# Embedding lookup, two feature-crossing layers and a tower on one core: eight product steps in whole float32, the embedding splits and a few other parts moved

## What was changed

Eight of the steps of tile 0 (n = 0, 1, 2, 4, 5, 6, 8, 9) are listed in `WHOLE`. There the products aren't split: `main` does two float32 matmuls with unsplit weights `w0_sb`, straight from `prod`, and ACT's and DVE's passes fall away. The unsplit weights get a place of their own, so that they live until step 9. `SPLIT_AT` becomes a table over all steps: for tile 1 part 0 at n = 9 and parts 1 and 2 both at step 11; for tiles 2 and 3 the parts one step later than before, at n = 9, 10 and at step 11 of the tile ahead. In the second column `between` comes behind `main`. The dense inputs are rounded in tile 1 rather than tile 0; the first tower weights are rounded one step later in the tail; two more `keep_busy` matmuls stand after the first spread batch.

```diff
-SPLIT_AT = [8, 9, 10]
+SPLIT_AT = {9: [(1, 0)], 11: [(1, 1), (1, 2)], 25: [(2, 0)], 26: [(2, 1)], 27: [(2, 2)],
+            41: [(3, 0)], 42: [(3, 1)], 43: [(3, 2)]}
+WHOLE = [0, 1, 2, 4, 5, 6, 8, 9]
...
+def whole(tile, n):
+    return tile * SLOTS + n in WHOLE
+
+def halves(steps_done):
+    return steps_done - len([n for n in WHOLE if n < steps_done])
...
+        w0_sb = gram_flat[:, NA * WA:NA * WA + (CHUNKS + 1) * H]
...
             def main(tile, n):
...
                 if tile == 0 and n == 0:
+                    pe.wait_ge(w0_sum, 1)
+                if tile == 0 and n == 2:
                     pe.wait_ge(w0_ready, 1)
...
-                if s < LAST:
-                    pe.wait_ge(hi_done, count(tile, SLOTS, n + 1))
+                done = count(tile, SLOTS, n + 1)
+                if whole(tile, n):
+                    pe.wait_ge(mult_done, done)
+                    for a in range(2):
+                        k = 2 * s + a
+                        mm = nc.tensor.matmul(x1_ps[:, :], w0_sb[:, k * H:(k + 1) * H], prod[:, s, a, :],
+                                              start=(k == 0), stop=False)
+                    mm.then_inc(main_done, 1)
+                elif s < LAST:
+                    pe.wait_ge(hi_done, halves(done))
...
-                if s > 0:
-                    pe.wait_ge(lo_done, count(tile, SLOTS, n))
+                if s > 0 and not whole(tile, n - 1):
+                    pe.wait_ge(lo_done, halves(done - 1))
...
                         base_rows(tile, c + 1)
-                        between(tile, n)
+                        if c != 1:
+                            between(tile, n)
...
-                    if not turn:
+                    if not turn or c == 1:
                         between(tile, n)
...
             spread_batch(0)
+            keep_busy(1, 512, x1_ps)
+            keep_busy(1, 256, x1_ps)
             spread_batch(1)
...
             def products_hi(tile, n):
                 s = n % STEPS
+                if whole(tile, n):
+                    return
...
             def do_tile(tile):
...
-                    if n in SPLIT_AT and tile + 1 < TILES:
-                        split_emb(tile + 1, [SPLIT_AT.index(n)])
-                    if first and n == 6:
+                    for t, p in SPLIT_AT.get(tile * SLOTS + n, []):
+                        split_emb(t, [p])
+                    if tile == 1 and n == 2:
                         dense_high()
...
-                    if last and n == -3:
+                    if last and n == -2:
                         weights_high(0)
...
             def multiply(tile, n):
...
-                    dve.wait_ge(hi_done, count(tile, SLOTS, n - STEPS + 1))
+                    if whole(tile, n - STEPS):
+                        dve.wait_ge(main_done, count(tile, SLOTS, n - STEPS + 1))
+                    else:
+                        dve.wait_ge(hi_done, halves(count(tile, SLOTS, n - STEPS + 1)))
...
             def products_lo(tile, n):
                 s = n % STEPS
+                if whole(tile, n):
+                    return
...
             def do_tile(tile):
...
-                    if n in SPLIT_AT and tile + 1 < TILES:
-                        split_emb(tile + 1, [SPLIT_AT.index(n)])
+                    for t, p in SPLIT_AT.get(tile * SLOTS + n, []):
+                        split_emb(t, [p])
...
-                    if first and n == 10:
+                    if tile == 1 and n == 5:
                         dense_low()
...
-            nc.vector.tensor_tensor(w0a_sb, w0a_sb, w0b_sb, ALU.add).then_inc(w0_sum, 1)
+            nc.vector.tensor_tensor(w0_sb, w0a_sb, w0b_sb, ALU.add).then_inc(w0_sum, 1)
```

More of the change, by code:

```diff
@@ L468, in main @@
                 if s == LAST:
-                    pe.wait_ge(lo_done, count(tile, SLOTS, n + 1))
+                    pe.wait_ge(lo_done, halves(done))
                     nc.tensor.matmul(x1_ps[:, :], w0_hi[0:LROWS, CHUNKS, :], prod_hi[0:LROWS, s, 0, :],
@@ L648, in find_batch, with keep_busy @@
                 mm.then_inc(found_done, 1)
-            def keep_busy(times, n):
+            def keep_busy(times, n, o=sel_ps[1][:, 0, :]):
                 for _ in range(times):
-                    nc.tensor.matmul(sel_ps[1][:, 0, 0:n], small_a[0:KEYS_A, 0:P], small_a[0:KEYS_A, 0:n],
+                    nc.tensor.matmul(o[:, 0:n], small_a[0:KEYS_A, 0:P], small_a[0:KEYS_A, 0:n],
                                      start=True, stop=True)
@@ L786, in take_h1 @@
                     act.wait_ge(main_done, TILES * SLOTS)
-                    act.wait_ge(lo_done, TILES * SLOTS)
+                    act.wait_ge(lo_done, halves(TILES * SLOTS))
                 act.wait_ge(h1_ps_done, m + 1)
@@ L864, in _ @@
             act.wait_ge(w0_sum, 1)
-            copy(w0_hi[:, :, :].rearrange("p k h -> p (k h)"), w0a_sb).then_inc(w0_hi_done, 1)
+            copy(w0_hi[:, :, :].rearrange("p k h -> p (k h)"), w0_sb).then_inc(w0_hi_done, 1)
             hot_batch(2)
@@ L921, in products_lo @@
                 s = n % STEPS
-                dve.wait_ge(hi_done, count(tile, SLOTS, n + 1))
+                if whole(tile, n):
+                    return
+                dve.wait_ge(hi_done, halves(count(tile, SLOTS, n + 1)))
                 if tile > 0 or n >= STEPS:
@@ L1102, in _ @@
             n = CHUNKS * H
-            subtract(w0_lo[:, :, :].rearrange("p k h -> p (k h)"), w0a_sb[:, 0:n],
+            subtract(w0_lo[:, :, :].rearrange("p k h -> p (k h)"), w0_sb[:, 0:n],
                      w0_hi[:, 0:CHUNKS, :].rearrange("p k h -> p (k h)").bitcast(F32))
-            subtract(w0_hi[64:96, CHUNKS, :], w0a_sb[64:96, n:n + H],
+            subtract(w0_hi[64:96, CHUNKS, :], w0_sb[64:96, n:n + H],
                      w0_hi[64:96, CHUNKS, :].bitcast(F32)).then_inc(w0_ready, 1)
```

## What the kernel has to compute

```python
for W in (W0, W1):                      # W0: 128 x (39*39), W1: 128 x (128*39)
    inter = (x[:, :, None, :] * x_emb[:, None, :, :]).reshape(B, last * F, D)
    x = jnp.einsum('bid,hi->bhd', inter, W)
    outs.append(x.sum(axis=-1))
h = jnp.concatenate([z, dense_ctx], axis=1)   # z: the two sums; 512 x 272
h = jnp.maximum(h @ W_top1 + b_top1, 0.0)           # 272 -> 512
h = jnp.maximum(h @ W_top2 + b_top2, 0.0)           # 512 -> 256
y = h @ W_top3                          # 256 -> 1
```

## Baseline

| | |
|---|---|
| median of 3 runs | 260.95 us (260.52 to 261.64) |
| the profiled execution | 261.07 us |
| its span, first to last instruction | 259.3 us |
| PE busy | 232.7 us, 90% of the span |
| DVE, ACT, POOL busy | 181.8, 163.7, 127.9 us |
| mean granted clock of PE | 0.961 |

### One profiled run, no edit

One profiled execution on the slowest core, in us unless ns is written; L12 is line 12 of the kernel. 1 busy time (PEld: TensorE's weight loads), 2 busy tenths in 40 slices (PEclk: granted clock), 3 DMA queues, 4 the chain that ended last, 5 costly groups with the idle time before them and its releaser, 6 DMA issues.

```text
span 259.3 us, 3680 instructions
## 1 busy us (share of the span) xinstructions
PE 232.7 (90%) x1296; PEld 197.9 (76%) x1296; DVE 181.8 (70%) x210; ACT 163.7 (63%) x239; POOL 127.9 (49%) x118
## 2 busy tenths in 40 slices
PE   1897998987549997999999989999997999899996
PEld 1887856655428786898887779978786998699994
DVE  3486579999377998567989866697995768832200
ACT  5918525566148898326899852769987247889122
POOL 4777778788877878778788777400000000000000
PEclk9997599997967999999999999999999999999999
DMA  6996013211113311100242111003211100000000
GB/s 186 308 381 196 7 30 66 39 38 36 31 13 64 47 37 38 39 14 4 36 65 36 39 38 31 4 15 58 37 31 32 32 3 1 0 3 1 3 0 0
DMA packets 19559, 13.23 MB, mean 51 GB/s; under 512 B 13867, under 2 KB 18379, under 8 KB 19332
## 3 DMA queue, kind: packets, MB, share of 16 engines
q1 hardware_dynamic: 15892, 12.05, 18.2%
q0 software_dynamic: 3648, 0.94, 3.2%
HBM read 10.35 MB, written 2.62 MB: 50 GB/s over the span
## 4 chain that ended last, share of the span: by engine, by line
PE 47%; POOL 21%; ACT 11%; issue 11%; DVE 7%; DMA 2%; DVEq 0%; ACTq 0%
POOL emb L379 21%; PE gz_ps L496 14%; PE x_ps L460 5%; PE x_ps L461 5%; ACT gram_sb L708 5%; PE x_ps L465 4%; PE sel_ps L442 4%; ACT prod_hi L708 3%; DVE prod L914 3%; DVE prod_lo L890 3%; PE gz_ps L486 2%; ACT embT L708 2%; PE gz_ps L488 2%; PE gz_ps L487 2%; PE t_ps L425 2%
## 5 line engine op out<-in xcount | busy, mean ns | idle before, releaser
L379 POOL DMA_INDIRECT emb<-tbl_dram,ids_sb x114 | 127.7, 1120 | 37.1 <-issue 34.4
L708 ACT ACTIVATE prod_hi<-prod 128x1024 fp32r<-128x1024 f32 x64 | 60.8, 951 | 17.4 <-DVE prod L914 16.5
L890 DVE TENSOR_TENSOR prod_lo<-prod,prod_hi 128x1024 fp32r<-128x1024 f32 x48 | 58.5, 1220 | 13.8 <-ACT prod_hi L708 13.8
L914 DVE TENSOR_TENSOR prod<-sel_ps,base_sb 128x1024 f32<-128x1024 f32 x48 | 58.4, 1218 | 8.2 <-PE sel_ps L442 6.6
L708 ACT ACTIVATE gram_sb<-gz_ps 128x320 f32<-128x320 f32 x64 | 42.6, 768 | 4.8 <-PE gz_ps L488 4.7
L496 PEld LDWEIGHTS gz_ps<-gram_sb,w_sb 128*128 128x128 f32 x312 | 37.0, 192 | 6.8 <-ACT gram_sb L708 5.7
L496 PE MATMUL gz_ps<-gram_sb,w_sb 128*128 128x128 f32 x312 | 37.7, 276 | 4.4 <-ACT gram_sb L708 4.4
L460 PE MATMUL x_ps<-prod_hi,w_hi 128*128 128x512 f32 x96 | 39.6, 413 | 0.7 <-ACT prod_hi L708 0.7
L461 PE MATMUL x_ps<-prod_hi,w_lo 128*128 128x512 f32 x96 | 38.5, 401 | 0.0
L442 PE MATMUL sel_ps<-embT,sel_r 79*128 79x512 f32 x96 | 32.4, 420 | 6.3 <-DVE prod L914 6.2
L465 PE MATMUL x_ps<-prod_lo,w_hi 128*128 128x512 f32 x96 | 30.4, 398 | 0.0
(11 more groups left out here) (125 smaller groups left out, 306.8 us busy)
## 6 DMA issues: line engine op xcount, KB each, us to landing
e_dram<-emb_split SPq DMA_DIRECT2D x64, 40.0 KB
e_diag<-e_dram SPq DMA_DIRECT2D x128, 20.0 KB
w_sb<-w_dram SPq DMA_DIRECT2D x1, 2496.0 KB
emb<-tbl_dram,ids_sb POOLq DMA_INDIRECT x114, 2.3
wt_sb<-wt_dram SPq DMA_DIRECT2D x2, 512.0 KB
gram_sb<-tables_a_dram SPq DMA_DIRECT2D x1, 640.0 KB, 4.2
gram_sb<-tables_b_dram SPq DMA_DIRECT2D x1, 640.0 KB, 6.4
prod<-w0a_dram SPq DMA_DIRECT2D x1, 448.0 KB, 6.9
```

The costliest lines, as they stand in the source:

```text
L379: pool.indirect_dma_start(emb[:, tile, f * D:(f + 1) * D], None, tables[f], bass.IndirectOffsetOnAxis(ap=ids_sb[:, tile * F + f:tile * F + ...
L708: return nc.scalar.activation(o, i, ACT.Copy)
L890: return nc.vector.tensor_tensor(o, whole, hi, ALU.subtract)
L914: nc.vector.tensor_tensor(prod[:, s, :, :], sel_ps[s % 2][:, :, :], base, ALU.mult).then_inc(mult_done, 1)
```

## Expected

Tile 1's gathers and the backlog before its transposes were taken to bound the kernel, then PE from 82 us; 261.07 - 8.6 - 2.8 + 0.5 + 0.2 - 0.3 = 250.1, median 250.0, range 247.3 to 255.0.

## On the chip

Faster: a run takes 4.6% less time than it did.

The changed kernel takes 249.53 us (median of 4 runs, 247.89 to 250.09) against 261.25 (4 runs, 260.52 to 261.64): ratio 0.9544, 95% interval 0.9492 to 0.9596. The forecast was 250.0. The profiled execution took 249.83 us with a span of 247.9, so 11.4 of span are gone. In the changed kernel's numbering the gathers are L392, ACT's copies L734, DVE's subtractions L918, the multiplication L945, the float32 matmuls L476, the transposes L424, layer2 L519.

A forecast was written before the change was run, and what follows sets the result against it.

The forecast's parts named there:

- What holds tile 1: Tile 1 is held by the fiftieth gather's issue and by the work left undone in front of its transposes.
- The gathers: On POOL, removing eight subtractions costing gathers 0.80 us each brings the fiftieth gather's issue 5.2 us earlier, to 67.6.
- PE's price: In tile 0, two float32 matmuls take 1.74 us, 0.34 more a step, covered before the landing.
- The handover: Tile 1's transposes start at 70.5, after landing at 69.9; low clock costs 1.7 us; gain 8.6 us.
- between: At n = 4 of tiles 1, 2, 3, layer2's matmuls fill 0.93 us of PE's gram wait: 2.8 us gained.
- Splits of tiles 2 and 3: Later splits cost 0.25 us at each of two handovers, 0.5 in all; 0.2 us of room behind tile 3's gathers.
- Tower weights and dense inputs: Later rounding of tower weights in the tail gains 0.3 us; dense inputs moved to tile 1 cost at most 0.2.
- (1): Gathers don't come earlier, tile 1's landing stays at 75.1 us: total 255.2 us, chance 0.13.
- (2): Tile 0 is bound by PE since a 512-column float32 matmul costs double, 1.7 us: total 258.5, chance 0.03.
- (3): Tile 3's last gather lands 2 to 3 us after ACT asks, gating a later handover: total 252.5, chance 0.10.
- (4): At the handovers to tiles 2 and 3, part 2 makes PE wait and the clock falls: 263 us, chance 0.04.
- (5): Whole steps save nothing, since waits on `mult_done` replace them and PE's order stays: 261 us, chance 0.02.

The follow-up runs named there:

- whole_none: The changed kernel with no whole step, all products split again: 255.90 us.
- splits_early: The changed kernel with the splits back at steps 8, 9 and 10 of each tile: 251.87 us.
- before_splits_late: The kernel before with nothing but the splits moved later: 257.76 us.
- dummy_sbuf: The changed kernel plus a useless DVE subtraction, both inputs in SBUF, ahead of the multiplication in each of the eight whole steps: 254.80 us.
- dummy_psum: The changed kernel plus a useless, equally long DVE multiplication, one input in PSUM, ahead of the multiplication in each whole step: 253.70 us.
- reduce_in_place: The changed kernel plus a useless DVE sum, one input in SBUF, where each whole step's subtraction stood, behind the multiplications: 248.96 us.
- no_keep_busy: The changed kernel without the two filling matmuls at the start: 249.86 us.
- between_first: The changed kernel with layer2's portion ahead of the main matmuls again in the second column: 252.73 us.
- fill_gap: The changed kernel with four unused float32 matmuls in PE's wait ahead of tile 1's transposes: 249.02 us.
- whole_six: The changed kernel with the third steps of columns 0 and 1 split again, six whole steps in place of eight: 251.42 us.
- fill_gap_nine: The changed kernel with step 10 whole too and four unused float32 matmuls in PE's wait ahead of tile 1's transposes: 248.62 us.

## Looking back

### Why the prediction was right, and where its steps missed

- **What holds tile 1** was the right reading. Both halves are shown: the landing (whole_none, PE waiting 5.44 us for it) and the backlog (splits_early, before_splits_late).
- **The gathers.** Predicted start 67.6, measured 66.42; landing 69.9 and 68.69. The subtractions' mean price holds: 6.3 us lie between dummy_sbuf and dummy_psum with eight of them, 0.79 each, for 0.80. The meetings left from 38 us on cost 1.9 in the changed kernel's trace, as counted (gathers at 42.03, 51.23, 57.65 and 63.45). What I missed is a tenth meeting, ahead of the stretch that I counted: in eleven of the fourteen profiled executions the gather at 22.1 to 22.3 us meets the addition of the layer weights, an addition with two inputs in SBUF, and lasts 1.64 to 1.84 us. In the changed kernel's it takes its plain 0.95, and the next one meets only the end of the addition (1.03). That, 0.8 us, is most of the 1.2. It was chance, not the change: the other kernels with the same start mostly have it. The Trainium skill infers that a `tensor_tensor` leaves DMAs issued on GpSimd alone, since writing descriptors needs the write interface and it takes only the read interface (SBUF — State Buffer, Who interferes with whom); for these indirect gathers dummy_sbuf shows the opposite, and the measurement decides. The same section's rule that a DVE instruction with two SBUF inputs contends with a GpSimd instruction that reads SBUF agrees with the 324 gathers. It also says that a DVE instruction with at most one SBUF input, outside the two-port modes, does not contend: dummy_psum and reduce_in_place agree.
- **PE's price.** Two float32 matmuls and the two partner matmuls behind them take 40.47 - 38.29 = 2.18 us in PE's timeline; less 0.47 that is 1.71, for 1.74. PE was ready at 64.9, inside 64.1 to 66.9, but partly by luck. Tile 0's transposes stand at 31.32, a microsecond below the floor of 32.3, since the missing meeting also brought tile 0's last gather earlier; and from there to the end of step 12 it is 33.6 us, where the sum had 31.8. Begun at 35.8, as in no_keep_busy, PE is ready at 69.6, just when the gather lands, and not at 67.6.
- **The handover.** Transposes predicted 0.6 behind the landing, measured 0.69. **The low clock was undersized**: 3.4 us of it were predicted to fall on work; it was low for 4.6 us of PE's work (69.38 to 74), so 2.3 lost, not 1.7. The transposes of tiles 1 and 2 stand 48.68 us apart, the 46.4 of the prediction and 2.3 more. The gain at tile 1, taken where the clock is back (the w_hi x lo matmuls, 83.53 to 74.25), is 9.3 for 8.6: an earlier landing and a longer low stretch that partly cancel.
- **between.** 0.93 a tile predicted; the wait shrank by 0.93, 0.90 and 0.90, the traces give 0.85.
- **Splits of tiles 2 and 3.** 0.25 predicted for each, and undersized. There is a new wait of 0.15 on PE; between_first's tiles are 47.45 apart where the kernel before has 47.11, 0.34 more; and in splits_early, with the splits back, they are 46.19 apart where the changed kernel has 46.60, 0.41 more. The later splits pay only at tile 1; a kernel that moves them there and nowhere else was not tried. The gathers of tile 3 didn't bind, and the 0.2 us of room that I counted was wrong: its last gather begins at 158.35 and lands 2.3 later like the fiftieth, an estimate, and its part 2 is split at 164.03 with no wait, so there were some 3.4 us. The last gather begins 4.9 earlier than before, about as counted; the split comes only 4.5 earlier, where I had 7.0.
- **Tower weights and dense inputs** were not tried alone. From tile 3's transposes to the end of the span it is 1.06 us less (84.3 to 83.24), of which the gram wait is 0.9, so 0.15 is left for the weights where 0.3 was predicted.
- **Sum.** 9.3 + 0.5 + 0.5 + 1.1 (tile 1, each further tile, the tail) = 11.4 of span, for 11.0. The landing came 1.2 us earlier than predicted, and the low clock (0.6), the late splits (0.2 to 0.3), `between` and the weights (0.15) took back a good part of that: the total is closer than its terms.
- **Rivals.** (1), gathers not earlier, is the time of whole_none, 255.9 for 255.2; it fell. (2), a doubled float32 price, fell on the 1.71. (3) and (4), a later handover that waits or drops the clock: PE waits 0.15 us there and the clock is 1.00 from 74 us on. (5), nothing saved, fell with the landing.

What stays open is the spread of some us within one kernel (250.64 to 254.37 for between_first): the traces show two sources, the meeting at 22 us and the clock at the start, and not how much each has in a given run.

### What to carry to other kernels

Where a long list of gathers on POOL sets when work may start, look at what DVE does beside them: the ones with two SBUF inputs held gathers up in every trace, and the ones with an input in PSUM and the sums never did (an exception with one SBUF input stands in the next section). Taking one away is worth its meeting even when DVE is idle. Put a wait for such a gather behind all work that doesn't need it, on every engine whose list it stands in. And an engine's idle time is no room by itself: the same 1.2 us of DVE, eight times, cost nothing in the median behind the multiplication and four us ahead of it.

### What the runs showed of the hardware

- A gather (0.94 us on POOL, 1.25 from start to start) that starts inside a two-input subtraction of 1.22 us ends 0.8 us after the subtraction, whether the subtraction's result is wanted or not; beside an equally long multiplication with a PSUM input, or a sum over one SBUF input, it keeps its 0.94.
- One instruction with a single SBUF input does hold a gather up, which the experiments here don't cover. At the start of reduce_in_place (POOL, then DVE), and in the same way in fill_gap (1.17 us), the gather ends 0.8 us behind a TENSOR_SCALAR that reads and writes SBUF; why it does so where the sum doesn't is not shown.

```profile
5.80 1.19 POOL L392 DMA_INDIRECT emb<-tbl_dram,ids_sb  x1 [0.30 <-issue]
...
5.76 0.42 DVE L1069 TENSOR_SCALAR x_sb<-x_sb 8x512 int32<-8x512 int32 x1
```

- PE's clock at the start is not a property of the program alone. Of the eleven profiled executions that have the two filling matmuls ahead of the second spread batch, seven show 1.00 from 23 to 33 us and four (whole_six, fill_gap, fill_gap_nine, reduce_in_place) 0.75 to 0.79, the mean of its two levels there, with the same instructions on PE up to there. The three without them show 0.50 (before), 0.58 (no_keep_busy) and 0.82 (before_splits_late), so it varies without the fillers too. In whole_six:

```profile
23.00:33.00 10.00, 10.00 (x50) 7.92 (x49) 5.61 (x9) 6.81 (x8) 7.65 (x8) 0.79 0.22 56
```
